# A decoder block on one core: another order of work between the Mamba stage and cross attention, and the unmasked arm of a branch placed first

## The chip, the cores and the metric

The kernel runs on one core of a Trainium2 chip. The metric is the time of one execution in microseconds (us). Before the change the median of three runs is 585.98 us (580.79 to 587.45).

The core's engines each run their own instruction stream and meet at semaphores: PE (TensorE, matrix products), DVE (VectorE), ACT (ScalarE), POOL (GpSimd) and SP, which here only issues DMA copies, one after the other, in the order in which they are written.

## The reference

Sixteen sequences of 56 tokens of width 128 (x), and for each a context of 1,500 rows. Three layers, each added to x:

```python
x = x + mamba2(layernorm(x), ...)                      # two heads, state 64, conv over 4 taps
x = x + cross_attention(layernorm(x), ctx, ctx, mask)  # 16 heads of 8; scores where mask == 0 become -1e-9
x = x + ffn(layernorm(x), ...)
# ffn: h = x + self_attention(rmsnorm(x)); h + moe(rmsnorm(h)), 8 experts, the top 2 of 8
```

The Mamba scan is computed as products of masked decay matrices: with M the matrix of decays times C·B for a pair of sequences, the state output is y = M x + D x. It is then gated by silu(z), normed over 256 channels (a sum of squares for each token), and multiplied by an output matrix. In the data that is timed the mask holds ones only, so no score is replaced.

## The kernel before

**Tiling.** The 16 sequences are 8 pairs of 112 tokens (`NP` = 8, `PT` = 112), and two halves of 4 pairs (`HP` = 4). The order on every engine is written out by hand; a semaphore is raised by each producer and waited for by each consumer.

**The Mamba stage** (up to about 48 us). After projections and convolution PE transposes the convolved x back to tokens in two halves (`transpose_x`), ACT applies silu to them (`take_x`, tile x_s), DVE builds the matrices m_t, to which a diagonal is added by POOL for the first half and by DVE for the second. PE forms the states y in `st`, DVE gates them into yg, ACT squares them, PE forms the output sums and the sums of squares (`mamba_output`), first for pair 0 alone. Pair 0 is added to x, normed (xn2), transposed, and multiplied by the query weights; its queries go to the tiles q_all, q_f and q_lo. Between these steps PE also computes keys and values of the first context batches (`key_product`, `value_product`). ACT copies keys to k_f, and POOL splits each third of a batch's keys into a rounded part k_hi and a rest k_lo (`split_keys`).

**A branch.** A single number tells whether any mask entry is zero. DVE, ACT and POOL each load it and branch (`by_mask`) to one of two copies of cross attention: the masked copy comes first in the instruction stream, the unmasked one behind it. PE and SP have no branch. The self attention and mixture that follow (the later stages) stand once, behind both copies.

**Maxima of batch 0** (`for u in range(NU)`, `NU` = 21). PE multiplies q_blk by k_hi in 21 units of 128 rows by 500 keys, in turn into three banks, and DVE takes the maximum of each (`read_max`, line 1138 before). Between the units PE does the rest of the Mamba output: `rest_output` for pairs 1 to 7, and for the rest of the tokens, in two pieces (pairs 1 to 3, and 4 to 7), the transposition of xn2 (`rest_input`) and the product with the query weights (`rest_query`). DVE adds each piece to x and takes its statistics (`rest_sums`), POOL norms it (lines 1813 and 1817 before). The constants `REST_INPUT_UNITS` and the like say behind which unit each step stands.

**Score steps.** Keys are copied by SP into a stacked layout k_stack (12 copies for a batch, `stack_keys`), and queries into q_parts (`load_query_parts`, 12 copies for pair 0 and 12 for each piece). POOL turns q_parts into q_stack (`stack_queries`, line 1781 before). The pipeline over batches then starts: an iteration has 12 steps, each with a score product `st<-q_stack,k_stack`, its exponential on ACT, the product with the values, and the maxima of the next batch.

**SP's queue** in this part, in its written order: 12 copies of batch 0's keys once all its three thirds are split, 34 small copies of constants, context batch 2, 12 copies of the queries of pair 0, one of ones once all of x is added, 12 of batch 1's keys once all three thirds are split, 12 and 12 of the queries of pieces 1 and 2, then in the pipeline context batch 3.

## Time and profile before

| | us |
|---|---|
| median of 3 runs | 585.98 |
| the profiled execution | 585.74 |
| its span in the profile | 583.9 |
| PE busy | 540.1 (92%) |
| DVE busy | 378.5 (65%) |
| ACT busy | 329.3 (56%) |
| POOL busy | 227.0 (39%) |

The mean granted clock of PE is 0.946 of full speed. In the page's row of 40 slices it is 5 or 6 tenths only between about 50 and 90 us, and 7 once, near 505 us. The page's chain of work that ended last runs through PE for 79% of the span, through DMA for 7% and DVE for 7%. Times in the rows are microseconds from the start of the span. The profiled execution's time is 1.84 us more than its span.

### The profile page before, as it was taken

What the parts mean: (1) busy time and instruction counts of PE and PEld (TensorE: products, weight loads), DVE (VectorE), ACT (ScalarE), POOL (GpSimd) and SP (SyncE); (2) the same over time, 40 slices, a digit from 0 to 9 for tenths busy, and PEclk for the clock granted to TensorE, in tenths of its full rate; (3) what the DMA queues carried; (4) which work ended last, traced back from release to release, by engine and by line L of the source; (5) the groups of instructions that cost most, each with busy time, mean ns of one, the idle gap of its engine ahead of it and who ended that gap; (6) DMA issues with size and microseconds to landing.
All of it is one profiled execution on the core that took longest, in us unless ns stands there. A gap on an engine that the chain in (4) does not pass through costs nothing.

```text
span 583.9 us, 15944 instructions
## 1 busy us (share of the span) xinstructions
PE 540.1 (92%) x6034; PEld 431.5 (74%) x6034; DVE 378.5 (65%) x761; ACT 329.3 (56%) x468; POOL 227.0 (39%) x195
## 2 busy tenths in 40 slices
PE   7885979899999999999999999999998788699996
PEld 7364857777777877878878778778786555599996
DVE  4963566576666676766666766667754677575654
ACT  1652036676666766666666766666665466534421
POOL 7494166253462453543633625436122224400000
PEclk9897568999999999999999999999997998799999
DMA  8335282548366375473573763845700210000001
GB/s 236 107 73 102 67 180 63 141 98 185 92 141 156 76 171 139 106 175 104 124 172 84 162 142 89 175 107 106 160 2 1 75 74 1 1 1 2 0 2 32
DMA packets 23583, 57.32 MB, mean 98 GB/s; under 512 B 7414, under 2 KB 16631, under 8 KB 23284
## 3 DMA queue, kind: packets, MB, share of 16 engines
q1 hardware_dynamic: 23540, 56.77, 41.5%
q8 instruction: 24, 0.39, 0.3%
q14 instruction: 19, 0.16, 0.1%
HBM read 18.03 MB, written 0.46 MB: 32 GB/s over the span
## 4 chain that ended last, share of the span: by engine, by line
PE 79%; DMA 7%; DVE 7%; ACT 4%; issue 2%; POOL 0%; SPq 0%; DVEq 0%; ACTq 0%; POOLq 0%
PE st L493 25%; PE mx L493 18%; PE ms L493 18%; PE pv L493 16%; DMA ctx<-in_ctx_t 7%; DVE part_max L1138 1%; DVE s_max L1225 1%; DMA x_sb<-in_x 1%; PE mx L866 1%; DVE s_rel L1231 0%; DVE ffn L995 0%; DVE stats L985 0%; DVE ffn L1275 0%; DVE xn L995 0%; ACT w_hi L1651 0%
## 5 line engine op out<-in xcount | busy, mean ns | idle before, releaser
L1138 DVE TENSOR_REDUCE part_max<-mx 128x1 f32<-128x500 f32 x329 | 221.2, 678 | 113.9 <-PE mx L493 113.9
L1446 ACT ACTIVATE p<-st 125x896 f32<-125x896 f32 x192 | 176.0, 917 | 88.3 <-PE st L493 85.6
L493 PE MATMUL mx<-k_hi,q_blk 128*128 128x500 f32 x329 | 161.8, 494 | 5.1 <-DVE q_blk L1119 3.7
L493 PEld LDWEIGHTS st<-q_stack,k_stack 97*125 97x125 f32 x768 | 112.9, 192 | 18.8 <-issue 12.4
L493 PE MATMUL st<-q_stack,k_stack 97*125 97x224 f32 x768 | 120.1, 279 | 0.6 <-ACT q_stack L1439 0.6
L493 PE MATMUL pv<-p,v 125*32 125x112 f32 x3072 | 94.7, 263 | 1.4 <-ACT p L1446 1.4
L493 PEld LDWEIGHTS pv<-p,v 125*32 125x32 f32 x3072 | 70.9, 110 | 22.4 <-issue 17.9
L493 PEld LDWEIGHTS mx<-k_hi,q_blk 128*128 128x128 f32 x329 | 64.6, 197 | 30.7 <-DVE part_max L1138 17.6
L1744 POOL TENSOR_TENSOR k_hi<-k_f,ones 128x500 fp32r<-128x500 f32 x48 | 49.0, 1020 | 62.2 <-ACT k_f L1428 61.9
L1747 POOL TENSOR_TENSOR k_lo<-k_f,k_hi 128x500 fp32r<-128x500 f32 x48 | 61.6, 1283 | 3.8
L1791 POOL TENSOR_TENSOR u_col<-u_mask 128x112 f32<-128x112 f32 x16 | 6.7, 420 | 129.2 <-DVE u_mask L1178 124.8
L493 PE MATMUL ms<-ctx,xw 128*128 128x500 f32 x96 | 50.4, 607 | 7.1 <-DMA ctx<-in_ctx_t 6.2
L493 PE MATMUL ms<-xw,ctx 128*125 128x128 f32 x384 | 50.1, 273 | 0.7 <-ACT v L1433 0.7
L493 PEld LDWEIGHTS ms<-xw,ctx 128*125 128x125 f32 x384 | 48.0, 188 | 2.3 <-ACT v L1433 0.9
L1428 ACT ACTIVATE k_f<-ms,xw 128x500 f32<-128x500 f32 x48 | 32.5, 678 | 20.8 <-PE ms L493 20.0
L493 PE MATMUL st<-r_part,w_hi 128*128 128x448 f32 x128 | 42.2, 392 | 0.4 <-DVE h_t L1385 0.3
L1700 ACT ACTIVATE silu<-st 128x448 f32<-128x448 f32 x32 | 17.3, 544 | 39.3 <-PE st L493 37.3
L1433 ACT COPY v<-ms 125x512 f32<-125x512 f32 x48 | 28.4, 591 | 8.7 <-PE ms L493 8.7
L1385 DVE TENSOR_TENSOR h_t<-silu,st 128x448 f32<-128x448 f32 x32 | 19.6, 620 | 19.8 <-ACT silu L1700 19.7
L1781 POOL TENSOR_TENSOR q_stack<-q_parts,cst 96x896 fp32r<-96x896 f32 x16 | 26.8, 1677 | 3.3 <-POOL q_blk L1773 3.1
L1773 POOL TENSOR_TENSOR q_blk<-q_all,cst 128x896 fp32r<-128x896 f32 x15 | 25.4, 1691 | 6.6 <-POOL k_lo L1747 3.3
L493 PEld LDWEIGHTS st<-r_part,w_hi 128*128 128x128 f32 x128 | 25.3, 197 | 3.2 <-DVE h_t L1385 1.2
(231 smaller groups left out, 617.3 us busy)
## 6 DMA issues: line engine op xcount, KB each, us to landing
k_stack<-k_hi SPq DMA_DIRECT2D x128, 187.5 KB, 4.7
ctx<-in_ctx_t SPq DMA_DIRECT2D x48, 250.0 KB, 2.7
k_stack<-k_lo SPq DMA_DIRECT2D x64, 187.5 KB, 4.7
w<-in_w SPq DMA_DIRECT2D x1, 2048.0 KB, 8.1
fw<-in_fw SPq DMA_DIRECT2D x1, 1029.0 KB, 11.8
xw<-in_xw SPq DMA_DIRECT2D x1, 516.0 KB, 4.0
mw<-in_mw SPq DMA_DIRECT2D x1, 450.5 KB, 4.9
x_sb<-in_x SPq DMA_DIRECT2D x1, 448.0 KB, 4.3
```

Source lines behind the costliest of these rows:

```text
L493: return pe.matmul(o, lhs, rhs, start=start, stop=stop, skip_group_check=True)
L1138: dv.tensor_reduce(part, scores, AX, ALU.max).then_inc(mx_read, 1)
L1385: dv.tensor_tensor(h_t[m % 2][:, n, :], silu_a[g % 2], st[g % 2][:, 1, 0:HALF], ALU.mult) \
L1428: ac.activation(key_buffer(b, n)[:, :], ms[:, 0:KB], ACT.Identity, bias=bk_col).then_inc(k_f_done, 1)
L1433: ac.copy(dst[:, :, :, 0:DK], ms[0:CK, :].rearrange("p (c h e) -> p c h e", c=4, e=DK)) \
L1446: ac.activation(split(p_sb[s % PB][:, :]), st[s % 2][0:CK, :, 0:HALF], ACT.Exp) \
L1700: ac.activation(silu_a[g % 2], st[g % 2][:, 0, 0:HALF], ACT.Silu).then_inc(sig["silu"], 1)
L1744: po.tensor_tensor(k_hi[b.parity][:, c], key_buffer(b, n)[:, :], ones[:, 0:1].broadcast_to([D, KB]), ALU.mult) \
L1747: po.tensor_tensor(k_lo[b.parity][:, c], key_buffer(b, n)[:, :], k_hi[b.parity][:, c].bitcast(F32), ALU.subtract).then_inc(k_lo_done, 1)
L1773: po.tensor_tensor(q_blk[b.parity][:, :].rearrange("p (h q) -> p h q", h=H), bc(q_all[:, bass.ds(b.count(S), S)].bitcast(F32), [D, H, S], ...
L1781: po.tensor_tensor(q_stack[b.parity][0:3 * GR, :].rearrange("p (g h q) -> p g h q", g=NG, h=GH), bc(q_parts[:, :, bass.ds(b.count(S), S)]. ...
L1791: po.tensor_tensor(u_col[:, :, :], u_mask[:, :, 0:S], u_mask[:, :, S:2 * S], ALU.add) \
```

## The change

It does five things.

1. Both `transpose_x` come directly behind one another, ahead of the last value product of batch 0.
2. The states of the first half go to the banks `mx` (those of the maxima) instead of `st`. DVE adds the diagonal to the first half of m_t and POOL to the second (before, the other way round), and POOL does so ahead of its last key split of batch 0.
3. The states of the second half and the output sums of pairs 1 to 3 are done while pair 0 is normed and its queries are made; the remaining output sums follow the first four units of the maxima. The three key products of batch 1 move from the Mamba stage to behind it and to the units 4 and 8; their splits on POOL come behind the branch. The constants move the other steps two or three units forward.
4. On POOL, `stack_queries` of batch 0 moves from behind the norm of both pieces to between them.
5. The unmasked copy of cross attention comes first in the stream, the masked one second, and each is followed by its own copy of the later stages.

PE has 627 rows in either order and SP's 100 are the same. The core of the diff (the later stages are moved into a function `later_stages` on DVE, ACT and POOL without another change):

```diff
 FIRST_ROW_UNIT = 4 * NKB + 4
 WARM_UP = 20
-BIAS_ROW_UNIT = 8
-REST_INPUT_UNITS, REST_QUERY_UNITS = (11, 15), (13, 17)
-REST_SUM_UNITS = (4, 8)
+NEXT_KEY_UNITS, BIAS_ROW_UNIT = (4, 8), 10
+REST_INPUT_UNITS, REST_QUERY_UNITS = (9, 13), (11, 15)
+REST_SUM_UNITS = (1, 5)
@@ -359,10 +359,10 @@
         def by_mask(eng, cross_attention):
 
             eng.wait_ge(flag_done, 1)
-            with eng.If(eng.value_load(flag[0:1, 0:1]) > 0):
+            with eng.If(eng.value_load(flag[0:1, 0:1]) < 1):
+                cross_attention(False)
+            with eng.Else():
                 cross_attention(True)
-            with eng.Else():
-                cross_attention(False)
 
         def keys_read(b):
...
             value_product(b0, 1)
             transpose_x(0)
-            value_product(b0, 2)
-            key_product(b1, 0)
             transpose_x(1)
-            key_product(b1, 1)
-
-            for c in range(2):
+
+            def y_bank(h, c):
+
+                return mx[h] if c == 0 else st[h][:, 1, :]
+
+            def state_product(h, c):
+
                 pe.wait_ge((sig["m_first"], sig["m_second"])[c], 1)
-                if c == 0:
-                    pe.wait_ge(sig["x_done"], 2)
-                for h in range(MH):
-                    for j in half_pairs[c]:
-                        last = mm(st[h][:, c, (j % HP) * PT:(j % HP + 1) * PT], x_s[:, j, h * HD:(h + 1) * HD],
-                                  m_t[:, j, h, :])
-                    last.then_inc(sig["y_ps"], 1)
-                if c == 0:
-                    key_product(b1, 2)
-
-            def mamba_output(j, o, ss):
+                pe.wait_ge(sig["x_done"], c + 1)
+                for j in half_pairs[c]:
+                    last = mm(y_bank(h, c)[:, (j % HP) * PT:(j % HP + 1) * PT], x_s[:, j, h * HD:(h + 1) * HD],
+                              m_t[:, j, h, :])
+                last.then_inc(sig["y_ps"], 1)
+
+            def mamba_sum(j, o):
 
                 for h in range(MH):
                     last = mm(o, yg[:, h, j * PT:(j + 1) * PT], w_outn[:, h, :], start=(h == 0), stop=(h == 1))
                 last.then_inc(sig["o_ps"], 1)
+
+            def mamba_squares(j, ss):
+
                 for h in range(MH):
                     last = mm(ss, sq[:, h, j * PT:(j + 1) * PT], ones[:, 0:1], start=(h == 0), stop=(h == 1))
                 last.then_inc(sig["ss_ps"], 1)
 
+            state_product(0, 0)
+            state_product(1, 0)
+            value_product(b0, 2)
             pe.wait_ge(sig["yg"], 2)
-            pe.wait_ge(sig["sq"], 1)
             pe.wait_ge(sig["z_done"], 4)
             pe.wait_ge(sig["w_outn"], 2)
-            mamba_output(0, pv[0:PT, 0:D], pv[0:PT, 256:257])
+            mamba_sum(0, pv[0:PT, 0:D])
+            state_product(0, 1)
+            pe.wait_ge(sig["sq"], 1)
+            mamba_squares(0, pv[0:PT, 256:257])
+            state_product(1, 1)
 
             pe.wait_ge(any_done, 1)
             mm(mx[0][0:1, 0:1], any_masked[:, :], ones[0:CK, 0:1]).then_inc(flag_ps, 1)
...
             last.then_inc(sig["bias_ps"], 1)
 
-            pe.wait_ge(sig["xn"], NP + 1)
-            pe.transpose(st[0][:, 0, 0:PT], xn2[:, 0, :], ident[0:PT, 0:PT]).then_inc(sig["u2_ps"], 1)
-            pe.wait_ge(sig["u2"], 1)
-            mm(st[0][:, 0, 128:128 + PT], wq_t, u2[:, 0:PT]).then_inc(sig["qa_ps"], 1)
-            pe.wait_ge(flag_done, 1)
-            pe.wait_ge(sig["bias"], 1)
+            key_product(b1, 0)
 
             def rest_output(j):
 
@@ -813,8 +815,18 @@
                     pe.wait_ge(sig["sq"], 2)
                 i = j // HP
                 at = 384 + j if i == 0 else j
-                mamba_output(j, st[i][0:PT, 1, (j - pieces[i].start) * D:(j - pieces[i].start + 1) * D],
-                             st[i][0:PT, 1 - i, at:at + 1])
+                mamba_sum(j, st[i][0:PT, 1, (j - pieces[i].start) * D:(j - pieces[i].start + 1) * D])
+                mamba_squares(j, st[i][0:PT, 1 - i, at:at + 1])
+
+            pe.wait_ge(sig["xn"], NP + 1)
+            pe.transpose(st[0][:, 0, 0:PT], xn2[:, 0, :], ident[0:PT, 0:PT]).then_inc(sig["u2_ps"], 1)
+            rest_output(1)
+            pe.wait_ge(sig["u2"], 1)
+            mm(st[0][:, 0, 128:128 + PT], wq_t, u2[:, 0:PT]).then_inc(sig["qa_ps"], 1)
+            for j in range(2, HP):
+                rest_output(j)
+            pe.wait_ge(flag_done, 1)
+            pe.wait_ge(sig["bias"], 1)
 
             def output_bias_row():
...
-                if u < NP - 1:
-                    rest_output(u + 1)
+                if u < HP:
+                    rest_output(u + HP)
+                if u in NEXT_KEY_UNITS:
+                    key_product(b1, 1 + NEXT_KEY_UNITS.index(u))
                 if u == BIAS_ROW_UNIT:
                     output_bias_row()
...
-            dv.tensor_tensor(m_t[:, pairs[1], :, :], m_t[:, pairs[1], :, :],
-                             bc(d_ident[:, :, :], [PT, HP, MH, PT], 1), ALU.add).then_inc(sig["m_second"], 1)
+            dv.tensor_tensor(m_t[:, pairs[0], :, :], m_t[:, pairs[0], :, :],
+                             bc(d_ident[:, :, :], [PT, HP, MH, PT], 1), ALU.add).then_inc(sig["m_first"], 1)
             dv.wait_ge(ld_k, 16)
             step(dv.tensor_scalar(key_masked[:, :, :], key_mask[:, :, :], 0, None, ALU.is_equal))
...
@@ -1100,10 +1118,12 @@
                 for j in js:
                     dv.bn_aggr(mv[:, j, :], stats[:, j, :]).then_inc(sig["aggr"], 1)
 
+            gate_output(0, 1)
             dv.wait_ge(sig["o_ps"], 1)
             dv.wait_ge(sig["rstd_done"], 2)
             add_mamba(range(0, 1), lambda j: pv[0:PT, 0:D])
             stats_of(range(0, 1))
+            gate_output(1, 1)
             dv.wait_ge(flag_ps, 1)
             dv.tensor_copy(flag[:, :], mx[0][0:1, 0:1]).then_inc(flag_done, 1)
...
-            take_values(Batch(None, 0), 2)
-            take_keys(Batch(None, 1), 0)
             take_x(1)
-            take_keys(Batch(None, 1), 1)
             ac.preload_act_table_set(LN_EXP)
-            take_keys(Batch(None, 1), 2)
+
             def square(c):
 
                 ac.wait_ge(sig["yg"], 2 * c + 2)
                 ac.activation(sq[:, :, halves[c]], yg[:, :, halves[c]], ACT.Square).then_inc(sig["sq"], 1)
 
             square(0)
+            take_values(Batch(None, 0), 2)
             ac.wait_ge(sig["ss_ps"], 1)
             rstd_of(2, pv[0:PT, 256:257], 1.0 / DI, slice(0, 1))
...
             def cross_attention(masked):
-                rest_rstd(0)
-                rest_rstd(1)
+                take_keys(Batch(None, 1), 0)
+                rest_rstd(0, False)
+                rest_rstd(0, True)
+                rest_rstd(1, False)
+                take_keys(Batch(None, 1), 1)
+                rest_rstd(1, True)
+                take_keys(Batch(None, 1), 2)
                 take_bias_row()
                 for i in range(len(pieces)):
                     rest_take(i)
...
-            for n in range(NKB):
+            for n in range(2):
                 split_keys(Batch(None, 0), n)
-            po.wait_ge(sig["m_half"], 1)
-            po.tensor_tensor(m_t[:, pairs[0], :, :], m_t[:, pairs[0], :, :],
-                             bc(d_ident[:, :, :], [PT, HP, MH, PT], 1), ALU.add).then_inc(sig["m_first"], 1)
-            po.wait_ge(sig["m_first"], 1)
-            for n in range(NKB):
-                split_keys(Batch(None, 1), n)
+            po.wait_ge(sig["m_half"], 2)
+            po.tensor_tensor(m_t[:, pairs[1], :, :], m_t[:, pairs[1], :, :],
+                             bc(d_ident[:, :, :], [PT, HP, MH, PT], 1), ALU.add).then_inc(sig["m_second"], 1)
+            po.wait_ge(sig["m_second"], 1)
+            split_keys(Batch(None, 0), 2)
 
             def block_queries(b):
...
                 po.wait_ge(q_blk_done, 1)
                 block_queries(Batch(None, 1))
+                split_keys(Batch(None, 1), 0)
                 for i, piece in enumerate(pieces):
+                    if i == 1:
+                        wait_query_parts(po, 0)
+                        stack_queries(Batch(None, 0))
                     p = slice(piece.start, piece.stop)
                     shape = [PT, p.stop - p.start, D]
                     po.wait_ge(sig["x1"], p.stop)
@@ -1817,8 +1850,8 @@
                     po.tensor_tensor(xn2[:, p, :], xn2[:, p, :], bc(rstd[:, p], shape, 2), ALU.mult) \
                         .then_inc(sig["xn_rest"], 1)
                     po.wait_ge(sig["xn_rest"], i + 1)
-                wait_query_parts(po, 0)
-                stack_queries(Batch(None, 0))
+                for n in range(1, NKB):
+                    split_keys(Batch(None, 1), n)
                 for i in range(1, len(query_tokens)):
                     low_queries(i)
...
             def cross_attention(masked):
...
                 pipeline(po, lambda i: iteration(i, masked))
+                later_stages()
+
+            def later_stages():
```

The order on POOL (GpSimd), behind the branch, from the second q_blk on, to where the rest of the queries is split (k_hi and k_lo are the split keys, xn the normed x, 384 wide for piece 1 and 512 for piece 2). Before:

```order
L1773 TENSOR_TENSOR q_blk<-q_all,cst 128x896
L1813 TENSOR_TENSOR xn<-x_sb,mv 112x384
L1817 TENSOR_TENSOR xn<-xn,rstd 112x384
L1813 TENSOR_TENSOR xn<-x_sb,mv 112x512
L1817 TENSOR_TENSOR xn<-xn,rstd 112x512
L1781 TENSOR_TENSOR q_stack<-q_parts,cst 96x896
L1799 TENSOR_TENSOR q_lo<-q_f,q_all 128x336
L1799 TENSOR_TENSOR q_lo<-q_f,q_all 128x448
L1714 MEMSET v 125x1944
```

and now:

```order
L1802 TENSOR_TENSOR q_blk<-q_all,cst 128x896
L1774 TENSOR_TENSOR k_hi<-k_f,ones 128x500
L1777 TENSOR_TENSOR k_lo<-k_f,k_hi 128x500
L1846 TENSOR_TENSOR xn<-x_sb,mv 112x384
L1850 TENSOR_TENSOR xn<-xn,rstd 112x384
L1810 TENSOR_TENSOR q_stack<-q_parts,cst 96x896
L1846 TENSOR_TENSOR xn<-x_sb,mv 112x512
L1850 TENSOR_TENSOR xn<-xn,rstd 112x512
L1774 TENSOR_TENSOR k_hi<-k_f,ones 128x500
L1777 TENSOR_TENSOR k_lo<-k_f,k_hi 128x500
L1774 TENSOR_TENSOR k_hi<-k_f,ones 128x500
L1777 TENSOR_TENSOR k_lo<-k_f,k_hi 128x500
```

q_stack now stands ahead of the norm of the 512-wide piece, and three key splits that stood ahead of the branch are among these rows.

The order on PE (TensorE) from the first transposition of xn (x3, piece 1) to the first row product (the one with ident_r, of the negated maxima). Before:

```order
L830 MATMUL st<-cst,xn 128x112 x3
L493 MATMUL mx<-k_hi,q_blk 128x500 x2
L493 MATMUL st<-u,xw 128x336
L493 MATMUL pv<-k_hi,q_blk 128x500
L493 MATMUL mx<-k_hi,q_blk 128x500
L830 MATMUL st<-cst,xn 128x112 x4
L493 MATMUL mx<-k_hi,q_blk 128x500
L493 MATMUL ms<-ident_r,neg_max 1x128 x4
L493 MATMUL pv<-k_hi,q_blk 128x500
L493 MATMUL st<-u,xw 128x448
L493 MATMUL mx<-k_hi,q_blk 128x500 x2
L493 MATMUL pv<-k_hi,q_blk 128x500
```

and now:

```order
L842 MATMUL st<-cst,xn 128x112 x3
L493 MATMUL mx<-k_hi,q_blk 128x500
L493 MATMUL ms<-row_sb,ones 112x128
L493 MATMUL pv<-k_hi,q_blk 128x500
L493 MATMUL st<-u,xw 128x336
L493 MATMUL mx<-k_hi,q_blk 128x500 x2
L842 MATMUL st<-cst,xn 128x112 x4
L493 MATMUL pv<-k_hi,q_blk 128x500
L493 MATMUL mx<-k_hi,q_blk 128x500
L493 MATMUL st<-u,xw 128x448
L493 MATMUL mx<-k_hi,q_blk 128x500
L493 MATMUL ms<-ident_r,neg_max 1x128 x4
```

The second transposition (x4) stood behind 16 of the 21 maxima (mx or pv with k_hi and q_blk) and stands now behind 14; the query products (st with u and xw) moved with it.

The order on DVE (VectorE) at the branch. Before, the row behind it in the stream is that of the masked arm (kept_scores):

```order
L1114 TENSOR_TENSOR row_sb<-row_sb,mx 1x128
L362 TENSOR_LOAD flag
L362 COMPARE_AND_BRANCH
L1119 TENSOR_TENSOR q_blk<-q_all,cst 128x896
L1144 SCALAR_TENSOR_TENSOR kept_scores<-mx,kept_rows 128x500
L1148 TENSOR_REDUCE part_max<-kept_scores 128x1
```

and now the unmasked arm's (part_max straight from the bank):

```order
L1134 TENSOR_TENSOR row_sb<-row_sb,mx 1x128
L362 TENSOR_LOAD flag
L362 COMPARE_AND_BRANCH
L1139 TENSOR_TENSOR q_blk<-q_all,cst 128x896
L1158 TENSOR_REDUCE part_max<-mx 128x1 x2
L1109 SCALAR_TENSOR_TENSOR x_sb<-st,rstd,x_sb 112x128 x3
```

## Rows read from the trace of the kernel before

**Rows 1.** Windows: busy us of PE, PEld, DVE, ACT, POOL; clock, DMA.

```profile
60.00:75.00 15.00, 13.95 (x56) 11.79 (x54) 9.63 (x30) 2.40 (x10) 2.52 (x3) 0.50 0.28 74
75.00:90.00 15.00, 12.61 (x40) 8.72 (x40) 8.55 (x17) 6.01 (x11) 9.49 (x8) 0.61 0.81 178
90.00:94.00 4.00, 4.00 (x46) 2.92 (x46) 2.68 (x4) 2.07 (x4) 2.29 (x2) 0.89 0.26 65
```

**Rows 2.** Timeline of PE, opening: start, us, instruction, idle before.

```profile
41.89 2.01 PE L493 MATMUL st<-m_t,x_s 112*128 112x112 f32 x16
...
55.23 0.76 PE L493 MATMUL mx<-k_hi,q_blk 128*128 128x500 f32 x1 [3.70 <-DVE q_blk L1119]
```

**Rows 3.** Timeline of ACT, opening: x_s, first queries.

```profile
37.05 1.02 ACT L1485 ACTIVATE x_s<-st 112x1024 f32<-112x1024 f32 x1 [0.28 <-PE st L734]
...
51.63 0.35 ACT L1522 ACTIVATE q_all<-st,bq_s 128x112 fp32r<-128x112 f32 x1 [0.92 <-PE st L493]
```

**Rows 4.** Timeline of DVE: mask added, the branch, then the arm's end.

```profile
35.36 1.09 DVE L1075 TENSOR_TENSOR m_t<-m_t,d_ident 112x896 f32<-112x896 f32 x1
...
49.83 0.27 DVE L1114 TENSOR_TENSOR row_sb<-row_sb,mx 1x128 f32<-1x128 f32 x1
53.88 1.09 DVE L1119 TENSOR_TENSOR q_blk<-q_all,cst 128x896 fp32r<-128x896 f32 x1 [3.78 <-issue]
...
460.51 0.28 DVE L1185 TENSOR_TENSOR o_all<-u_col,inv 128x112 f32<-128x112 f32 x1
460.70 1.08 DVE L1231 TENSOR_TENSOR s_rel<-st,s_max 128x896 f32<-128x896 f32 x1
```

**Rows 5.** Timeline of POOL: splits, mask added, x normed, q_stack.

```profile
33.02 1.25 POOL L1747 TENSOR_TENSOR k_lo<-k_f,k_hi 128x500 fp32r<-128x500 f32 x1
34.34 1.02 POOL L1744 TENSOR_TENSOR k_hi<-k_f,ones 128x500 fp32r<-128x500 f32 x1
35.44 2.53 POOL L1747 TENSOR_TENSOR k_lo<-k_f,k_hi 128x500 fp32r<-128x500 f32 x1
38.05 2.08 POOL L1764 TENSOR_TENSOR m_t<-m_t,d_ident 112x896 f32<-112x896 f32 x1
...
74.14 1.04 POOL L1813 TENSOR_TENSOR xn<-x_sb,mv 112x512 f32<-112x512 f32 x1 [5.51 <-DVE mv L1101]
...
76.38 1.68 POOL L1781 TENSOR_TENSOR q_stack<-q_parts,cst 96x896 fp32r<-96x896 f32 x1
```

**Rows 6.** Timeline of SP's queue: start, us of issuing, copies.

```profile
38.00 2.51 SPq L438 DMA_DIRECT2D k_stack<-k_hi  x4
...
66.75 2.48 SPq L448 DMA_DIRECT2D q_parts<-q_lo  x4
...
73.25 2.90 SPq L438 DMA_DIRECT2D k_stack<-k_hi  x4
...
95.79 2.49 SPq L448 DMA_DIRECT2D q_parts<-q_lo  x4
```

**Rows 7.** DMA issues: KB each, median us from issue to landing.

```profile
q_parts<-q_lo SPq DMA_DIRECT2D x4, 14.0 KB, 1.8
```

**Rows 8.** Timeline of PE: second transposition, batches 0 and 1 starting.

```profile
77.71 0.95 PE L830 MATMUL st<-cst,xn 112*128 112x112 f32 x4
...
84.57 1.15 PE L493 MATMUL st<-q_stack,k_stack 97*125 97x224 f32 x4 [0.65 <-ACT q_stack L1439]
...
108.86 0.68 PE L493 MATMUL st<-q_stack,k_stack 97*125 97x224 f32 x4
...
113.28 1.10 PE L493 MATMUL ms<-ctx,xw 128*128 128x500 f32 x2 [1.51 <-DMA ctx<-in_ctx_t]
...
136.41 1.10 PE L493 MATMUL ms<-ctx,xw 128*128 128x500 f32 x2 [0.37 <-DMA ctx<-in_ctx_t]
```

**Rows 9.** Timeline of DVE, the last additions.

```profile
578.88 1.13 DVE L1394 SCALAR_TENSOR_TENSOR acc<-ms,gates,acc 112x128 f32<-112x128 f32 x4 [0.63 <-PE ms L493]
```

**Rows 10.** Timeline of SP, the output.

```profile
580.03 0.36 SPq L486 DMA_DIRECT2D out_y<-acc  x1
```

More of the change, by code:

```diff
@@ L1695, in _ @@
[L1695 to L1706 removed]
+                later_stages()
```

378 lines of the change are left out of this document (193 added, 185 removed).

## The prediction

> **What bounds the kernel now.** I read the windows of the opening first, then the timelines of PE, DVE and POOL there, and last SP's queue. The windows show that PE is busy for 13.95 of 15 us between 60 and 75 us, yet at half of its granted clock, and at 0.61 up to 90 us; it is back at full shortly after 90 [rows 1]. From 108.86 us on, the first score product of batch 1, the loop over batches runs in a fixed beat: the key products at 113.28 and 136.41 are 23.13 us apart [rows 8]. The change touches neither the loop's order nor the later stages'. So what it is worth can be read at one place: when the first score product of batch 0 starts, now 84.57 us [rows 8]. All that is earlier before that point and not earlier at it is lost.
>
> **The head start.** The first states wait for both halves of x_s. They begin at 41.89 us [rows 2], but the first half of x_s is there at 37.05 + 1.02 = 38.07 [rows 3]. With two banks of their own and the diagonal added by DVE (done at 35.36 + 1.09 = 36.45 [rows 4], instead of by POOL at 38.05 + 2.08 = 40.13 [rows 5]) they start at 38.1: 3.8 us earlier. The statistics of pair 0 follow in the same order.
>
> The branch: DVE is through with row_sb at 50.10, the queries are there at 51.63 + 0.35 = 51.98 [rows 3], yet q_blk starts at 53.88, after 3.78 us of "issue" [rows 4]. DVE had jumped over the masked arm. At the end of the unmasked arm, where the next instruction is adjacent, DVE goes from o_all (460.51 + 0.28) to s_rel (460.70) with no idle time [rows 4]. I take the adjacent case for the new branch: q_blk starts with the queries, 1.9 us sooner relative to them; the other end, the stall kept, would leave these 1.9 us. Together q_blk would start near 53.88 - 3.8 - 1.9 = 48.2 us, and the first maximum near 49.5 instead of 55.23 [rows 2], with PE's gap of 3.70 us gone.
>
> **What holds it back: SP's queue and q_stack.** POOL now builds batch 0's q_stack between the two pieces of the norm, so PE's second transposition (behind unit 13) waits for q_parts of pair 0. When is that there? SP issues 12 key copies from 38.00 us, then 34 small copies and the context without a wait, and the last four copies of pair 0's queries from 66.75 to 69.23 [rows 6]. Each takes 2.48 / 4 = 0.62 us to issue, so the last goes out at 68.6 and lands 1.8 us later [rows 7]: 70.4 us, which is 32.4 us after SP's start. That start waits for the last key split of batch 0, which ended at 35.44 + 2.53 = 37.97 [rows 5]. Nothing in this queue of fixed lengths is made shorter, and its start moves back, since POOL adds a diagonal ahead of the split:
>
> - POOL starts the addition when the products of m_t are done, at 35.36 (DVE's next row [rows 4]): 2.08 for it, 1.02 for k_hi, 1.25 for k_lo [rows 5], 0.2 between them: 39.9 us.
> - DVE adds its own diagonal at the same moment. The k_lo that met this row took 2.53 instead of 1.25 us [rows 5], so contention costs up to 1.28: 41.2 us.
>
> So SP starts 1.9 to 3.2 us later, and q_parts of pair 0 is there at 72.3 to 73.6 us. Then POOL needs 0.1 + 1.68 for q_stack and 76.38 - 74.14 = 2.24, less 0.1, for the two operations of the norm [rows 5]: the norm of piece 2 is done at 76.3 to 77.6. In the kernel before it was done at 76.3, ahead of q_stack. The earlier head of the chain is thus spent: PE comes to its second transposition at about 62 us by the head start and stands idle for some 15 us.
>
> **From there to the first score product.** Before: second transposition 77.71, first score product 84.57, 6.86 us [rows 8], with 5 of the 21 maxima in between. Now 7 maxima stand there; two more at DVE's pace of about 0.65 us give 1.3, so 8.2 us. The first score product starts at 76.4 + 8.2 = 84.6 to 77.7 + 8.2 = 85.9 us, that is 0 to 1.3 us later than 84.57. Between the ends I take 0.7.
>
> **A second link** runs through the same queue. Two key thirds of batch 1 are now split behind the norm, 2 x (1.02 + 1.25 + 0.16) = 4.9 us, so they are done at 81.3 to 82.6 (before, SP took up batch 1 at 73.25 [rows 6], held by the sum of x, not by these splits). From 73.25 to the last query copy's end at 95.79 + 2.49 = 98.28 SP issued for 25.0 us [rows 6]; now that ends at 106.3 to 107.6. The last lands 1.2 us behind, and 1.8 us later q_stack of batch 1 is there: 109.3 to 110.6. PE reaches that product at 84.6 + 24.29 = 108.9 to 110.2 (84.57 to 108.86 [rows 8]). PE waits 0.4 us more, which is taken back at the next key product, where it stood 1.51 us for the context copy [rows 8], whose last third follows the last value product and not SP. Cost: none. The cover is that 1.1 us more of idle time.
>
> **Later stages, and the end.** The second copies are not executed. But at the end DVE must jump over the masked arm. Its last addition ends at 578.88 + 1.13 = 580.01 [rows 9]; a jump as long as the first, 3.78, ends at 583.8, while the output, issued at 580.03 [rows 10], is done about 583.5. The cost is 0 to 0.3, and I take 0.3. The Trainium skill ("Runtime: NRT & Kernel Launch", section "Instruction fetch mechanics") has it that a taken branch whose target lies outside the two pages held costs a fetch of the target page. By that rule the first stall goes and one is left at the end; without it the sum would have neither the 1.9 nor the 0.3. The stall at 53.88 and the missing one at 460.70 agree with it.
>
> **Sum**, against the profiled execution: 585.74 + 0.7 + 0.3 = 586.7 us. That execution is 0.24 below the median of 585.98; I forecast **586.7**, no change. About 1% (5.9 us) is what a measurement of this kernel can tell from no change: the three runs before span 6.7 us.
>
> **Rivals.**
>
> - **A, the queue holds (0.62):** as above, 585.7 to 587.3.
> - **B, the head start comes through (0.05):** if q_parts of pair 0 were there by about 61 us, POOL would not wait. SP would still take up batch 1 at about 73.0 and end at 98.0, and q_stack of batch 1 would be there at 101.1 instead of 108.86: 7.8 us gained, about 578. Against it stand 32.4 us of unchanged copies.
> - **C, the clock comes back (0.15):** if PE runs at full clock from its second transposition on, the products between it and the score steps shrink behind DVE's seven maxima, 6.5 instead of 8.2 us, and batch 0's iteration loses its slow start. That is 24.29 against 23.13 - 0.37 = 22.76 us, 1.5 [rows 8]. The time is 586.7 - 1.7 - 1.5 = 583.5. Against it: PE was busy for 13.95 of the 15 us from 60 to 75 and stayed at half all the time [rows 1]. The page "TensorE: Matmul & The Clock Gate" (Part 1, "The HAM clock gate") of the Trainium skill says that sustained activity releases the throttle; by it C would be likely, but in those 15 us this trace does not agree.
> - **D, the clock stays low (0.08), slower:** PE's idle time before the second transposition grows from none to some 15 us. Now the slow clock lasts from 84.57 to about 90.9 in batch 0's iteration (0.89 is the mean of 90 to 94 [rows 1]), 6.3 us for 1.5, or 0.24 us for each. If it lasts through that iteration and most of the next, 25 us more, it costs 6: 593. It decides from 20 us more on; below that it is in the band of no change.
> - **E, the second link grows (0.10):** if both splits meet DVE's rows, 2 x 1.28 = 2.6 us more on POOL, of which 1.1 are covered: 588.2; with slower issuing as well, 590.
>
> **How the numbers follow.** The likeliest case gives 586.7. The range is 582 to 590: it takes in A, C, E and the lower part of D, with 1.5 us for the spread of runs. Faster by over 1%: B and a lucky part of C, 0.08. Slower by over 1%: most of D and a little of E, 0.08. Within 1%: 0.84.
>
> **What would show it.** In the profile after: the first maximum near 49.5 us and q_blk with no "issue" in front; SP's first key copy at 40 to 41; POOL's q_stack of batch 0 at 72.4 to 73.7, idle before it, and PE's second transposition right behind the norm, at 76.4 to 77.7, with 13 us or more of idle time; the first score product at 84.6 to 85.9. If q_stack starts before 68 us, or the first score product before 80, I am wrong and B is right. If the first score product is where I put it and the time is off by more, the clock is at fault.

## The result: slower by 0.8%, with SP's queue starting where it was forecast

The median after is 586.3 us (583.14 to 591.33, 20 runs), against 581.67 us (579.08 to 587.45, 20 runs) before. The ratio is 1.008, 95% interval 1.0055 to 1.0105: slower, by less than the 1% that the prediction called "no change". 586.7 was forecast. The profiled execution took 583.28 us, span 581.5.

The windows of the kernel after (first number behind the stretch: its length; then busy time of PE, PEld, DVE, ACT and POOL, the granted clock, the DMA share), for the stretches of [rows 1]:

```profile
60.00:75.00 15.00, 1.14 (x3) 0.34 (x1) 1.34 (x3) 0.97 (x2) 2.63 (x2) 0.50 0.25 67
75.00:90.00 15.00, 11.62 (x43) 7.47 (x45) 7.08 (x12) 5.39 (x9) 12.29 (x12) 0.65 0.53 114
90.00:94.00 4.00, 4.00 (x59) 3.01 (x62) 2.97 (x6) 2.76 (x4) 2.54 (x3) 1.00 1.00 202
```

PE is busy for 1.14 us of the 15 in which it worked for 13.95 before; the clock is 0.50 in both, the lower of its two levels (1.2 of 2.4 GHz). Now the two ends of that gap. The timelines of PE and of DVE after, with the states, the blocked queries, the first maximum, the second transposition, and the first score product of batch 0 and of batch 1 (compare [rows 2, 4, 8]):

```profile
36.74 2.01 PE L493 MATMUL mx<-m_t,x_s 112*128 112x112 f32 x16 [0.33 <-ACT x_s L1508]
...
47.14 0.47 PE L493 MATMUL mx<-k_hi,q_blk 128*128 128x500 f32 x1 [0.27 <-DVE q_blk L1139]
...
45.79 1.09 DVE L1139 TENSOR_TENSOR q_blk<-q_all,cst 128x896 fp32r<-128x896 f32 x1 [1.73 <-ACT q_all L1543]
...
59.61 1.53 PE L493 MATMUL mx<-k_hi,q_blk 128*128 128x500 f32 x2
76.26 1.01 PE L842 MATMUL st<-cst,xn 112*128 112x112 f32 x4 [15.12 <-POOL xn L1850]
...
84.88 0.67 PE L493 MATMUL st<-q_stack,k_stack 97*125 97x224 f32 x4 [0.65 <-ACT q_stack L1462]
...
109.68 0.70 PE L493 MATMUL st<-q_stack,k_stack 97*125 97x224 f32 x4 [1.66 <-POOL q_stack L1810]
```

POOL and SP after (compare [rows 5, 6]; SP's rows are issues, the second number is the time that the queue spent on them):

```profile
34.54 3.35 POOL L1794 TENSOR_TENSOR m_t<-m_t,d_ident 112x896 f32<-112x896 f32 x1 [1.77 <-DVE m_t L1084]
37.97 1.02 POOL L1774 TENSOR_TENSOR k_hi<-k_f,ones 128x500 fp32r<-128x500 f32 x1
39.06 1.25 POOL L1777 TENSOR_TENSOR k_lo<-k_f,k_hi 128x500 fp32r<-128x500 f32 x1
...
72.29 1.68 POOL L1810 TENSOR_TENSOR q_stack<-q_parts,cst 96x896 fp32r<-96x896 f32 x1 [18.17 <-DMA q_parts<-q_lo]
...
75.16 1.04 POOL L1850 TENSOR_TENSOR xn<-xn,rstd 112x512 f32<-112x512 f32 x1
...
40.34 2.52 SPq L438 DMA_DIRECT2D k_stack<-k_hi  x4
...
61.72 1.29 SPq L427 DMA_DIRECT2D ctx<-in_ctx_t  x3
63.06 5.39 SPq L448 DMA_DIRECT2D q_parts<-q_all  x8
68.50 2.48 SPq L448 DMA_DIRECT2D q_parts<-q_lo  x4
...
81.08 2.51 SPq L438 DMA_DIRECT2D k_stack<-k_hi  x4
...
103.71 2.50 SPq L448 DMA_DIRECT2D q_parts<-q_lo  x4
```

The reader is to see one chain. POOL's last key split ends at 40.31 (39.06 + 1.25), SP's first key copy goes out at 40.34, the last query copy at 70.98, and POOL, idle for 18.17 us "<-DMA q_parts<-q_lo", starts q_stack at 72.29. The norm ends behind it, and PE, idle for 15.12 us "<-POOL xn", transposes at 76.26. "idle before, releaser" in the page's group says the same for the kernel as a whole:

```profile
L1810 POOL TENSOR_TENSOR q_stack<-q_parts,cst 96x896 fp32r<-96x896 f32 x16 | 26.8, 1677 | 27.5 <-DMA q_parts<-q_lo 24.4
```

| Step | before | forecast | after |
|---|---|---|---|
| states begin | 41.89 | 38.1 | 36.74 |
| first maximum | 55.23 | 49.5 | 47.14 |
| SP's first key copy | 38.00 | 40 to 41 | 40.34 |
| q_stack of batch 0 | 76.38 | 72.4 to 73.7 | 72.29 |
| second transposition | 77.71 | 76.4 to 77.7 | 76.26 |
| first score product, batch 0 | 84.57 | 84.6 to 85.9 | 84.88 |
| first score product, batch 1 | 108.86 | 109.3 to 110.6 | 109.68 |
| span | 583.9 | | 581.5 |

From SP's first key copy on every place is within 0.2 us of where the prediction put it (ahead of it the opening came 1.4 and 2.4 us earlier), and still the profiled execution is 2.5 us shorter than the one before, and the median 4.6 us longer. Two questions follow: is the queue the cause, and against which "before" did I count?

### The profile page after: what moved, and what is told of

Read it like the earlier page. It is cut to its first block, busy times and chain, and to the rows that moved or that the text cites. A ratio compares the mean times of both kernels' runs of the same rounds, so it can differ in the third digit from the quotient of the medians.

```text
span 581.5 us, 15949 instructions
## 1 busy us (share of the span) xinstructions
PE 527.8 (91%) x6034; PEld 420.8 (72%) x6034; DVE 378.1 (65%) x761; ACT 329.0 (57%) x468; POOL 227.3 (39%) x195
## 4 chain that ended last, share of the span: by engine, by line
PE 67%; SPq 9%; DVE 8%; DMA 7%; issue 3%; POOL 3%; ACT 2%; POOLq 0%; DVEq 0%; ACTq 0%
PE st L493 20%; PE ms L493 15%; PE mx L493 15%; PE pv L493 15%; DMA ctx<-in_ctx_t 6%; SPq L448 4%; SPq L438 3%; DVE conv L1065 2%; SPq L465 1%; SPq L464 1%; DVE s_max L1245 1%; DMA x_sb<-in_x 1%; DVE decay L1078 1%; POOL k_lo L1777 1%; DMA q_parts<-q_lo 1%
## 5 line engine op out<-in xcount | busy, mean ns | idle before, releaser
L493 PE MATMUL mx<-k_hi,q_blk 128*128 128x500 f32 x329 | 159.7, 488 | 2.2 <-DVE part_max L1158 1.6
L493 PEld LDWEIGHTS st<-q_stack,k_stack 97*125 97x125 f32 x768 | 111.8, 190 | 20.5 <-issue 13.6
L493 PE MATMUL st<-q_stack,k_stack 97*125 97x224 f32 x768 | 118.9, 277 | 2.3 <-POOL q_stack L1810 1.7
L1777 POOL TENSOR_TENSOR k_lo<-k_f,k_hi 128x500 fp32r<-128x500 f32 x48 | 60.3, 1256 | 3.8
```

Of the source, the lines that this page charges most:

```text
L493: return pe.matmul(o, lhs, rhs, start=start, stop=stop, skip_group_check=True)
L1777: po.tensor_tensor(k_lo[b.parity][:, c], key_buffer(b, n)[:, :], k_hi[b.parity][:, c].bitcast(F32), ALU.subtract).then_inc(k_lo_done, 1)
```

## Experiments

All ratios are to the kernel before, run beside each on the same chip. The theories: **Q**, SP's queue and POOL's order set the scores of batches 0 and 1; its rivals are the place of the code (**P**), the half clock behind PE's idle time (**C**), and POOL's order without the queue. This is what all kernels gave; the last column is the span less the time at which batch 1's first score product starts.

| Kernel | median us | ratio (95%) | SP's first key copy | 2nd transposition | 1st score | batch 1's | rest |
|---|---|---|---|---|---|---|---|
| before, first profile | | | 38.00 | 77.71 | 84.57 | 108.86 | 475.0 |
| before, again | 580.3 | 1.0001 (0.9971-1.003) | 35.03 | 75.44 | 82.42 | 106.78 | 471.6 |
| before, unmasked first | 578.77 | 0.9983 (0.9958-1.0007) | 36.91 | 75.62 | 81.61 | 104.91 | 471.3 |
| before, small copies late | 581.0 | 0.9982 (0.9949-1.0014) | 35.30 | 75.61 | 82.18 | 103.83 | 473.5 |
| after | 586.3 | 1.008 (1.0055-1.0105) | 40.34 | 76.26 | 84.88 | 109.68 | 471.8 |
| after, masked first | 586.78 | 1.0105 (1.0058-1.0153) | 40.85 | 78.19 | 86.51 | 111.33 | 473.3 |
| after, q_stack behind norms | 584.75 | 1.0056 (1.0027-1.0085) | 40.42 | 61.00 | 74.63 | 107.20 | 474.3 |
| after, q_stack behind splits | 577.1 | 0.9936 (0.9911-0.996) | 40.53 | 59.93 | 75.42 | 101.30 | 473.4 |
| after, small copies late | 574.6 | 0.9887 (0.9851-0.9923) | 41.63 | 66.04 | 74.39 | 99.85 | 473.2 |
| after, both of these | 568.21 | 0.9776 (0.9731-0.9821) | 40.34 | 60.93 | 68.02 | 92.99 | 471.4 |
| the same, addition late | 567.44 | 0.9747 (0.9693-0.9802) | 36.48 | 61.15 | 67.93 | 93.99 | 474.4 |
| after, addition late | 580.74 | 0.9958 (0.9927-0.9988) | 36.62 | 72.02 | 80.37 | 105.80 | 473.2 |
| after, 48 extra products | 586.53 | 1.0051 (1.0019-1.0082) | 42.22 | 78.69 | 87.04 | 112.30 | 473.7 |
| after, 78 extra products | 586.17 | 1.0077 (1.0044-1.011) | 41.66 | 80.39 | 87.14 | 111.77 | 475.2 |

The rest is 471.3 to 475.2 us in all of them, while batch 1's first score product moves by 19 us. So the time follows that product, and not batch 0's (see the run with q_stack behind the norms). The spread of 3.9 us in the rest also says what one pair of traces cannot tell: 471.6 and 475.0 are two executions of the same kernel.

### The kernel before, once more

No edit.

> The kernel before, once more, for another trace. Theory Q (SP's queue fixes when the changed kernel reaches the score steps, while the kernel before is paced there by PE's clock, which differs between executions): ratio 1.000, and a trace of an execution near 581 us shows a granted clock above 0.65 between 40 and 84 us and the first score product before 84.57 us, at 80 to 83. Theory B (the branch and the second copies of the later stages cost the 4.6 us): the first score product again at 84.6 within 0.5 us, at whatever time.

580.3 us, ratio 1.0001. But its trace is not that of the first profile. POOL, DVE's addition and SP there, and PE's first score product:

```profile
33.76 1.25 POOL L1747 TENSOR_TENSOR k_lo<-k_f,k_hi 128x500 fp32r<-128x500 f32 x1
35.09 3.23 POOL L1764 TENSOR_TENSOR m_t<-m_t,d_ident 112x896 f32<-112x896 f32 x1
...
34.22 1.74 DVE L1075 TENSOR_TENSOR m_t<-m_t,d_ident 112x896 f32<-112x896 f32 x1
...
35.03 2.51 SPq L438 DMA_DIRECT2D k_stack<-k_hi  x4
...
82.42 1.15 PE L493 MATMUL st<-q_stack,k_stack 97*125 97x224 f32 x4 [0.65 <-ACT q_stack L1439]
```

Two things differ from [rows 5]. The k_lo ahead of SP's first copy took 1.25 us and not 2.53: here it starts 0.46 us ahead of DVE's addition, and it is the addition that is long (1.74 us; 1.09 in [rows 4], where it starts 0.08 us ahead of k_lo). And all of the opening is 1.7 us earlier (states at 40.19, not 41.89). So the queue starts at 35.03 and not at 38.00, and the first score product is at 82.42, not 84.57, as Q expected (80 to 83). The expected higher clock is not there: from 40 to 84 us it is 0.63, and 0.65 in the first profile.

### The order of the arms, both ways

In the kernel after, undone; and in the kernel before, made alone. With the arms goes what stands behind them: in the first the later stages stand once again, in the second they are copied into both arms.

```diff
-            with eng.If(eng.value_load(flag[0:1, 0:1]) < 1):
-                cross_attention(False)
-            with eng.Else():
-                cross_attention(True)
+            with eng.If(eng.value_load(flag[0:1, 0:1]) > 0):
+                cross_attention(True)
+            with eng.Else():
+                cross_attention(False)
```

> The changed kernel with the order of the arms undone: masked arm first, one copy of the later stages behind both. Theory Q: q_blk starts about 2 us later than at 45.79, behind an idle time of 3 to 4 us, but PE still comes to its second transposition long before q_stack; first score product again near 84.9, time within 0.3% of the changed kernel (584 to 588, ratio to the kernel before 1.005 to 1.010). Theory B (second copies and the jump at the end cost): 3 to 5 us faster than the changed kernel, ratio to before 0.998 to 1.002.

> The kernel before with only the arms turned round and the later stages in both. Theory Q: the stall of 3.78 us before q_blk is gone, PE's gap shrinks by 1.9 us, and nothing holds that gain back, since PE comes to its transpositions last: 1.5 to 4 us faster, ratio 0.993 to 0.998. Theory B: slower, ratio 1.004 to 1.008.

DVE's blocked queries in the first, and PE's second transposition:

```profile
49.68 1.09 DVE L1139 TENSOR_TENSOR q_blk<-q_all,cst 128x896 fp32r<-128x896 f32 x1 [5.35 <-issue]
...
78.19 1.01 PE L842 MATMUL st<-cst,xn 112*128 112x112 f32 x4 [8.78 <-POOL xn L1850]
```

The stall is back, 5.35 us of "issue", and q_blk starts at 49.68 instead of 45.79. PE's idle time before the transposition falls from 15.12 to 8.78 us and swallows it: 586.78 us, as the kernel after. (The transposition itself comes 1.93 us later, since SP's queue started 0.51 us later in this execution and took 1.4 us longer up to the last query copy; the first score product is at 86.51, where 84.9 was expected.) P falls as the cause of the loss. In the kernel before the stall goes (q_blk waits 1.49 us for q_all, and PE's gap ahead of the first maximum is 1.86 us instead of 3.70 [rows 2]), though the opening of that execution was 1.9 us late (states at 42.08), and its first score product comes at 81.61. The timed runs show less than I expected: 0.9983, an interval that holds 1.

### q_stack of batch 0 at two other places on POOL

```diff
                 for i, piece in enumerate(pieces):
-                    if i == 1:
-                        wait_query_parts(po, 0)
-                        stack_queries(Batch(None, 0))
...
+                wait_query_parts(po, 0)
+                stack_queries(Batch(None, 0))
```

The lines with + stand behind both norms and both key splits of batch 1 in the first, behind both norms but ahead of the splits in the second (this one undoes step 4 of the change alone).

> The changed kernel with q_stack of batch 0 on POOL behind the norm of both pieces and the two key splits of batch 1. Theory Q: the second transposition no longer waits for SP (starts before 62 us), SP takes up batch 1's keys at about 71.6 instead of 81.1, first score product near 74.5 (q_parts at 72.2 plus q_stack), first score product of batch 1 near 98.5 to 100 instead of 109.7; 8 to 11 us faster than the changed kernel, ratio to before 0.985 to 0.991. Theory C (the clock after PE's idle time costs, not the queue): at most 3 us faster than the changed kernel.

> The changed kernel with one edit undone: q_stack of pair 0 on POOL behind both norms, as before the change, but still ahead of the key splits of b1. Queue theory with its second link: second transposition near 60, first score near 75, but the key splits of b1 wait behind q_stack (74 us and later), SP's copies of b1's keys begin near 79 to 80 and q_parts of b1 land near 105 to 106, so that the first score of b1 comes at 107 to 109 instead of 109.7; time 1 to 3 us below the changed kernel, 583 to 585. Rival (only the second transposition and the first score matter, b1's link has slack): 9 us below, 577, as with q_stack last.

POOL behind the splits, and then ahead of them, with SP's key copies of batch 1 there:

```profile
61.97 1.26 POOL L1777 TENSOR_TENSOR k_lo<-k_f,k_hi 128x500 fp32r<-128x500 f32 x1
72.70 1.68 POOL L1810 TENSOR_TENSOR q_stack<-q_parts,cst 96x896 fp32r<-96x896 f32 x1 [9.46 <-DMA q_parts<-q_lo]
...
72.18 1.68 POOL L1810 TENSOR_TENSOR q_stack<-q_parts,cst 96x896 fp32r<-96x896 f32 x1 [13.75 <-DMA q_parts<-q_lo]
...
77.46 1.25 POOL L1777 TENSOR_TENSOR k_lo<-k_f,k_hi 128x500 fp32r<-128x500 f32 x1
...
78.73 2.10 SPq L438 DMA_DIRECT2D k_stack<-k_hi  x3
```

PE's first score product of batch 1, in the same order:

```profile
101.30 0.70 PE L493 MATMUL st<-q_stack,k_stack 97*125 97x224 f32 x4 [1.42 <-POOL q_stack L1810]
...
107.20 1.18 PE L493 MATMUL st<-q_stack,k_stack 97*125 97x224 f32 x4 [6.47 <-POOL q_stack L1810]
```

In both the second transposition comes at 60 to 61 us and the first score product at 75, some 10 us earlier than after. But one is 9.2 us faster than the kernel after, the other 1.6. With q_stack ahead of the splits, these wait for the same copies, SP takes up batch 1 at 78.73, and batch 1's product comes at 107.20, after 6.47 us in which PE waits for its q_stack. With the splits first SP takes it up at 72.09 and the product is at 101.30 (98.5 to 100 was expected; the ratio, 0.9936, lies outside the expected 0.985 to 0.991, though the 9.2 us lie within 8 to 11). Of the 10 us by which the first score comes earlier, only 1.6 are left in the time while the second link stands.

### The 32 small copies out of the queue

```diff
-            for head in range(H):
-                (p, a), (q, r) = host_rows(head), pair_rows(head)
-                at, f_at = XW["wo"][0] + a * D, FW["wo"][0] + a * D
-                sp.dma_start(wo_pairs[q:q + DK, r, :], xw_d[p:p + DK, at:at + D]).then_inc(ld_p, 16)
-                sp.dma_start(fwo_t[head * DK:(head + 1) * DK, :], fw_d[p:p + DK, f_at:f_at + D]).then_inc(ld_p, 16)
...
+                if i.reg is None and i.k == 14:
+                    load_output_rows()
```

Not shown: the two copies of pair_mask get a semaphore of their own, so that DVE's use of it does not wait for the 32 late ones.

> The changed kernel with the 32 small copies of wo and fw (16 heads, two copies each) taken out of SP's queue ahead of q_parts of pair 0 and issued in iteration 14 of the pipeline's tail. Nothing on POOL, PE, DVE or ACT moves. In the changed kernel those 32 copies took the queue from about 46 to 58 us (0.33 us each). Queue theory (SP's issues ahead of q_parts set the second transposition): q_parts of pair 0 about 11 us earlier, landing near 61; q_stack near 61.5, second norm near 64, second transposition near 65 instead of 76.3; b1's keys follow on SP near 70, their q_parts near 93, q_stack near 97; first score 74 to 76 instead of 84.9, first score of b1 about 98 to 99 instead of 109.7; time 9 to 11 us below the changed kernel, 573 to 577. Rival one (POOL's order alone costs, the queue does not): no earlier q_parts use, within 1 us of the changed kernel. Rival two (b1's link takes it all back): first score early but first score of b1 at 107 or later, time within 3 us of the changed kernel.

> The kernel before with the 32 small copies in the pipeline's tail. There q_stack of pair 0 stands behind both norms and the second transposition waits for the maxima, so the queue is hidden: q_parts land 11 us earlier for nobody but q_stack, first score 1 us earlier at most; b1's score follows the first. Queue theory: ratio to before 0.995 to 1.000, 578.5 to 582. Rival (the issues themselves disturb the engines wherever they stand, or the before kernel too is paced by the queue): 570 to 574.

> The changed kernel with both: the 32 small copies in the pipeline's tail, and q_stack of pair 0 on POOL behind both norms and the key splits of b1. Queue theory: second transposition at 60 (as with q_stack last alone), q_parts landing near 61, q_stack near 62.5 when the splits are done, first score 68 to 70, SP's copies of b1's keys begin at 62 to 63 and their q_parts come near 86, first score of b1 92 to 94; time 569 to 573, the lowest of all. Rival (PE's clock at half, or the ScalarE evictions of the maxima, bound the stretch from 60 to 75): first score not before 74, time as with q_stack last alone, 577.

SP, POOL and PE in the kernel after with the copies late:

```profile
50.38 1.24 SPq L459 DMA_DIRECT2D pair_mask<-in_cst  x2
51.66 1.54 SPq L427 DMA_DIRECT2D ctx<-in_ctx_t  x3
...
58.27 2.49 SPq L448 DMA_DIRECT2D q_parts<-q_lo  x4
...
62.07 1.68 POOL L1815 TENSOR_TENSOR q_stack<-q_parts,cst 96x896 fp32r<-96x896 f32 x1 [6.62 <-DMA q_parts<-q_lo]
...
66.04 1.01 PE L847 MATMUL st<-cst,xn 112*128 112x112 f32 x4 [3.47 <-POOL xn L1855]
...
99.85 0.69 PE L498 MATMUL st<-q_stack,k_stack 97*125 97x224 f32 x4 [1.28 <-POOL q_stack L1815]
```

Apart from that semaphore nothing but SP's queue was changed. (In the kernel after the 32 copies took it from 50.43 to 61.68 us, not from 46 to 58.) Now q_stack comes at 62.07 instead of 72.29, the product of batch 1 at 99.85: 574.6 us, 1.9% less than the kernel after (0.9887 against 1.008). In the kernel before the same edit brings 0.9982, an interval that holds 1: there q_stack stands last, and nobody waited for the copies. So Q holds, and it is the change that put the queue on the path. With both edits the time is 568.21 us (6 runs; 569 to 573 was expected), 2.2% below the kernel before; this version beats both. What bounds it is the second link again (PE waits 1.83 us for batch 1's q_stack):

```profile
92.99 0.69 PE L498 MATMUL st<-q_stack,k_stack 97*125 97x224 f32 x4 [1.83 <-POOL q_stack L1815]
```

### POOL's addition behind the last split

```diff
+            split_keys(Batch(None, 0), 2)
             po.wait_ge(sig["m_half"], 2)
             po.tensor_tensor(m_t[:, pairs[1], :, :], m_t[:, pairs[1], :, :],
                              bc(d_ident[:, :, :], [PT, HP, MH, PT], 1), ALU.add).then_inc(sig["m_second"], 1)
             po.wait_ge(sig["m_second"], 1)
-            split_keys(Batch(None, 0), 2)
```

> The changed kernel with POOL's addition of the diagonal to m_t (3.35 us there) put behind the last split of pair 0's keys instead of ahead of it. Queue theory: the last k_lo ends near 36 to 37.5 instead of 40.3, SP's first key copy starts then, and everything that the queue sets follows: second transposition 72 to 73.5 instead of 76.3, first score 81 to 82.5 instead of 84.9, first score of b1 105.5 to 107 instead of 109.7, time 3 to 4 us below the changed kernel. Rival one: the addition now ends at 39 to 41, late for PE's output products of pair 1 (39.99 in the changed kernel); the opening's DVE and PE chain grows by 1 us, first maximum 48, but the queue's gain stays. Rival two (start of the queue does not matter, only its copies of q_parts): within 1 us of the changed kernel.

> The kernel with small copies in the tail and q_stack of pair 0 last, and POOL's addition to m_t put behind the last split of pair 0's keys as well. SP's queue then starts 3 us earlier, but in that kernel q_stack already stands behind POOL's key splits of b1 (63.27, no wait for a DMA), and b1's copies start when those splits are done. Queue theory: nothing waits for the earlier start, first score and b1's score as there in relation to the second transposition, time 567 to 570, within 1 us of 568.2. Rival (an earlier queue always pays): 565 or less.

```profile
35.35 1.25 POOL L1777 TENSOR_TENSOR k_lo<-k_f,k_hi 128x500 fp32r<-128x500 f32 x1
36.67 3.23 POOL L1795 TENSOR_TENSOR m_t<-m_t,d_ident 112x896 f32<-112x896 f32 x1
...
36.62 1.87 SPq L438 DMA_DIRECT2D k_stack<-k_hi  x3
...
72.02 1.01 PE L842 MATMUL st<-cst,xn 112*128 112x112 f32 x4 [10.52 <-POOL xn L1850]
...
105.80 0.69 PE L493 MATMUL st<-q_stack,k_stack 97*125 97x224 f32 x4 [1.05 <-POOL q_stack L1810]
```

The queue starts at 36.62 instead of 40.34, and all that hangs on it is 3.9 to 4.5 us earlier; the time falls by 5.6 us to 580.74, more than the 3 to 4 that I expected. The opening of this execution was a late one, though (states at 38.14, not 36.74). Against the three executions with the addition ahead of the split and a late opening (the table's 41.63, 41.66 and 42.22) the queue starts 5.0 to 5.6 us earlier, which fits the 5.6 us of the time. In all five kernels that have q_stack between the norms and the small copies in place, batch 1's product comes 69.2 to 70.5 us behind SP's first key copy (109.68 - 40.34 = 69.3; here 105.80 - 36.62 = 69.2). Added to the fastest version the same edit changes nothing beyond the interval (567.44 against 568.21): there POOL's splits stand between the queue and q_stack.

### PE kept at work in its idle time

```diff
                 piece = pieces[i]
+                if i == 1:
+                    pe.wait_ge(sig["bias_all"], 1)
+                    for _ in range(48):
+                        mm(ms[:, 0:128], ones[:, :], ones[:, :])
                 pe.wait_ge(sig["xn_rest"], i + 1)
```

> The changed kernel with 48 extra products of 128 columns on PE, of constants, into a bank that nobody reads any more, in the 15 us in which PE waits for the second norm. They are extra work, nothing else changes. What the half clock costs behind the idle stretch: with PE kept busy the granted clock from 75 to 90 should be 0.9 to 1.0 instead of 0.65, and the 8.6 us from second transposition to first score shrink to 6 to 6.5 (6.0 was measured at a full clock), first score 82.4 to 83. Second-link theory: b1's first score hangs on SP's queue and POOL's splits alone and stays at 109.4 to 109.9, so that the time is that of the changed kernel within 1 us. Rival (the clock is what the change loses): b1's score moves along, time 2 to 3 us below the changed kernel or more, since a busy engine keeps its clock later on too.

With 48 products PE stood idle for 6.48 us again, and from 75 to 90 us the granted clock was 0.64 as in the kernel after: the test did not reach its question. So once more with 78:

> As the run with 48 extra products, but 78 of them, of 0.2 us each, so that PE works up to 0.5 to 1 us ahead of the second transposition and its clock has no time to fall. (With 48 the engine stood idle again for the last 6.48 us, and from 75 to 90 the clock was 0.64, as in the changed kernel.) Now the granted clock from 75 to 90 should be 0.9 or more and the first score come 6 to 6.5 us behind the second transposition instead of 8.35 to 8.6. Second-link theory: first score of b1 stays 33.4 us behind the second transposition (109.68 less 76.26), the time that of the changed kernel within 1 us. Rival (the half clock behind the idle stretch is what the change loses): b1's score and the end come 2 to 2.5 us earlier.

```profile
60.00:75.00 15.00, 14.83 (x113) 13.90 (x113) 2.52 (x6) 1.40 (x4) 1.43 (x1) 0.89 0.26 69
75.00:90.00 15.00, 12.58 (x81) 10.29 (x80) 5.71 (x10) 3.75 (x7) 13.50 (x12) 0.91 0.44 96
...
80.39 0.55 PE L846 MATMUL st<-cst,xn 112*128 112x112 f32 x4
...
87.14 1.05 PE L493 MATMUL st<-q_stack,k_stack 97*125 97x224 f32 x4 [0.65 <-ACT q_stack L1466]
...
111.77 0.69 PE L493 MATMUL st<-q_stack,k_stack 97*125 97x224 f32 x4 [1.48 <-POOL q_stack L1814]
```

The clock is 0.91 from 75 to 90 us, most of it at the upper level, and the first score product follows the transposition after 6.75 us instead of 8.62. (The products overran the norm; the transposition came at 80.39.) Yet batch 1's product is 70.1 us behind SP's first key copy, as before, with 1.48 us of waiting for q_stack, and the time is 586.17 us against 586.3. C falls as the cause of the loss: the half clock costs 1.9 us in this stretch, and the second link covers it.

## Why the prediction was right, and by what luck

- **The head start: right, a bit larger.** Forecast 49.5 for the first maximum, measured 47.14. Of the 2.4 us the pace of the opening explains 1.2 to 1.7: in the kernels with the same order whose opening ran late it is at 48.4 to 48.8.
- **The branch: right.** q_blk waits 1.73 us "<-ACT q_all" and no longer for "issue"; the arm's order undone brings 5.35 us back. The Trainium skill ("Runtime: NRT & Kernel Launch", section "Instruction fetch mechanics") has a taken branch to a page not held wait for its fetch. The rows agree: 3.78 and 5.35 us of "issue" with the jump over the masked arm, none with the adjacent one (there DVE waits 1.73 us for q_all, behind which a shorter stall would not show).
- **The queue: the mechanism right, its starting point not.** The step "SP starts 1.9 to 3.2 us later" put the start at 39.9 to 41.2, and it was 40.3. But it counted from 38.00, where one execution had both a late opening and a k_lo of 2.53 us [rows 5]. In three other executions of kernels with the order of before the start is at 35.03 to 36.91. Against the two with the same pace of opening as the profile after, the addition ahead of the split costs 40.34 - 35.03 = 5.3 and 40.34 - 35.30 = 5.0 us, not 1.9 to 3.2; late openings against each other (41.63 to 42.22 less 36.91) give 4.7 to 5.3. The rows after show what it is made of: POOL waits 1.77 us for m_t, which the k_lo of before did not have to, and adds for 3.35. **This is the term that was mis-sized.** 84.57 was too late a reference for the same reason: against 82.42 the first score product comes 2.5 us later and not 0.3 (0.7 was forecast).
- **POOL's addition: in the range.** It took 3.35 us where [rows 5] have 2.08. It meets DVE's addition with two inputs in SBUF (34.43 to 35.52). I had put the 1.28 us for such a meeting into the upper end. The Trainium skill ("SBUF — State Buffer", section "Who interferes with whom") says that a DVE instruction with two SBUF inputs contends with a GpSimd instruction that reads SBUF; 3.35 against 2.08 agrees.
- **From the transposition to the first score product:** forecast 8.2, measured 8.62; at a clock of 0.91, 6.75, where rival C had 6.5. The clock in that stretch was 0.65, neither back at once (C) nor low for longer (D): from 90 to 94 us it was 1.00. With that, batch 0's iteration lost most of its slow start: PE was at batch 1's product 23.14 us after batch 0's (109.68 - 1.66 - 84.88), not 24.29. This part of C came (1.5 forecast, 1.15 measured) and gained nothing, because q_stack of batch 1 was not there.
- **The second link: right in time, wrong in its weight.** Forecast 109.3 to 110.6 for batch 1's q_stack, measured 109.46 (107.78 + 1.68). "Cost: none" was wrong. PE waited 1.66 us for it and not 0.4, and the 1.51 us of cover at the next key product [rows 8] is 0.27 us in the repeated kernel before. So the step "what it is worth can be read at one place", batch 0's first score product, failed too: with q_stack behind the norms that product came 10 us earlier and the time fell by 1.6. In all 14 traces the time follows batch 1's.
- **The end: too dear by 0.3.** The output goes out at 577.61, and the span ends 3.9 us later, as before (580.03, 583.9) and as with the arms' order undone (580.72, 584.6). Nothing waits for the jump. The forecast counted from the output's landing at 583.5 (580.03 and the 3.5 us that the trace of before gives from issue to landing), but the span ended at 583.9, behind a jump that would end at 583.8.

Together: from the profiles, batch 1's product is 2.9 us later than in the repeated kernel before, and the span 3.1 us longer (581.5 against 578.4). The medians say 4.6. The profiled execution after was one of the shorter ones (583.28 against 586.3), with the early opening; two kernels with the same POOL order and queue that opened late, those with extra products on PE, have batch 1's product at 111.8 to 112.3. If most timed runs opened late, that would fill the gap, and their granted clocks fit: 0.947 to 0.961 in the 14 runs after of more than 585 us, 0.958 to 0.973 in the other six. But no trace of one exists; the run with the masked arm first took 586.39 us with an early opening; and the rest behind batch 1's product varies by more than the gap. So the 1.5 us stay open. The forecast of 586.7 came near 586.3 because two errors cancelled, and that was luck: the sum stood on one of the longer executions of before (585.74 where the median of 20 runs is 581.67), and its surcharge was too small by about as much (1.0 us, where the medians are 4.6 apart). "No change" held by the bound of 1%, but the interval of 1.0055 to 1.0105 is a loss.

## What to carry over

Work that is pulled forward on one engine gains only what the queue that it waits for lets through. Look which operation of the changed order waits for the queue's last issue, and keep it behind everything that could go ahead without it; here that order and 32 small copies issued late turned a loss of 0.8% into a gain of 2.2%. And before a step is counted from one trace of the kernel before, ask which of its rows (here a k_lo of 2.53 us, where the median of its 48 is 1.26) are that execution's own.

## What the hardware showed that was not expected

The same program opens at two paces. In 14 profiles the granted clock from 10 to 30 us is 0.91 in seven and 0.83 in the other seven, and in kernels with the same order the states start 1.0 to 1.9 us later in the latter. The window from 12 to 20 us of the first profile of before (late), and of after (early):

```profile
12.00:20.00 8.00, 8.00 (x21) 4.64 (x21) 5.24 (x22) 1.73 (x3) 0.00 (x0) 0.57 0.90 271
...
12.00:20.00 8.00, 8.00 (x27) 4.43 (x27) 5.93 (x24) 2.81 (x4) 0.00 (x0) 0.79 0.88 277
```

PE is busy for all of these 8 us, at 0.57 in the one and 0.79 in the other. The 40 products ahead of them, which only keep PE at work, last 6.07 to 6.87 us in the seven late openings and 7.22 to 7.55 in the early ones. What chooses between the two was not tested.

PE's busy time did not tell its clock here. From 60 to 75 us PE was busy for 13.95 of 15 us at 0.50 in the kernel before, and for 12.01 us at 1.00 in the kernel after with 48 extra products.
